# Layer 1 attention of a two-layer cross-attention kernel: undivided probabilities, a ones column in V, scores in two row halves

### Which function is being tuned?

```
q = split_heads(layernorm(x) @ q_w.T + q_b)        # 16 heads of 32
k = split_heads(ctx @ k_w.T + k_b)
v = split_heads(ctx @ v_w.T + v_b)
scores = einsum('bhqd,bhkd->bhqk', q, k) / sqrt(32)
scores = where(mask, -inf, scores)
probs = softmax(scores)
x = x + einsum('bhqk,bhkd->bhqd', probs, v)
x = x + ffn0(layernorm(x))                         # rows quantised, ternary weights
x = x + attention1(layernorm(x)) @ Wo + bo         # 16 heads of 64, no mask
x = x + ffn1(layernorm(x))                         # a 512x512 matrix from a sparse spectrum
```

### What was edited?

- Stage X's probabilities are no longer divided before the values. The exp takes a bias that multiplies them by 256 and gives no sum; all eight X units now take the exp by head.
- V of stage X has 33 columns per head instead of 32: the last one is 1 in the high part and 0 in the low part, so the values' matmul gives the sum. `add_attention` takes the reciprocal of it, multiplies, and adds to the stream. A bank of values now holds one unit (8 heads x 33) instead of 128 tokens and 16 heads.
- Stage X's scores and mask are multiplied in two halves of the array's rows, each with two heads of a group and a bank of its own. K0, Q0 and their biases get the order of heads that this needs, and the mask row is loaded to two partitions.
- The X low parts and the rows of stage W's first pair move to POOL, one low part of Y moves to DVE, and the slot lists are new.

```diff
+HV = H0 + 1
 
-HEADWISE = {("X", 0), ("X", 2), ("X", 4), ("X", 6), ("X", 7), ("Y", 1), ("Y", 3), ("Y", 4), ("Y", 6)}
+HEADWISE = {("X", 0), ("X", 1), ("X", 2), ("X", 3), ("X", 4), ("X", 5), ("X", 6), ("X", 7), ("Y", 1), ("Y", 3), ("Y", 4), ("Y", 6)}
-ROWS_BY_POOL = {(2, 0), (2, 2), (3, 0), (3, 2)}
+ROWS_BY_POOL = {(0, 0), (2, 0), (2, 2), (3, 0), (3, 2)}
-LOW_BY_POOL = {("X", 1), ("X", 4), ("X", 5), ("X", 6), ("X", 7), ("Y", 0), ("Y", 1)}
+LOW_BY_POOL = {("X", 0), ("X", 1), ("X", 2), ("X", 3), ("X", 4), ("X", 5), ("X", 6), ("X", 7), ("Y", 0)}
...
@@ POOL @@
-                if unit_at(g - 1):
+                if unit_at(g - 1) and unit_at(g - 1)[0] == "Y":
                     normalise(*unit_at(g - 1))
...
@@ ACT, exp @@
+                    if stage == "X":
+                        act.activation(bound[:, U % 2, :], mx[:, U % 4, :], ACT.Identity, bias=k["factor"][:, F_LNP:F_LNP + 1],
+                                       scale=k["factor"][:, F_N0:F_N0 + 1]).then_inc(bounded, 1)
...
                     for h in range(8):
                         cols = slice((h % 4) * KEYS, (h % 4 + 1) * KEYS)
+                        total = dict(accum_out=sm[:, U % 4, h:h + 1]) if stage == "Y" else {}
                         ins = act.activation(pr[U % 3][:, h // 4, cols], sc[:, U % 2, h // 4, cols], ACT.Exp, bias=bound[:, U % 2, h:h + 1],
-                                             scale=k["factor"][:, f:f + 1], accum_out=sm[:, U % 4, h:h + 1])
+                                             scale=k["factor"][:, f:f + 1], **total)
...
@@ DVE @@
+            def add_attention(use):
+
+                N, (t, half), b = FILL[use], unit_place("X", use[2]), use[3]
+                heads = wb[:, N % WB, 0:8 * HV].rearrange("p (h e) -> p h e", h=8)
+                r = rsum[:, :].rearrange("p (h u) -> p h u", u=1)
+                dve.wait_ge(bank_full, N + 1)
+                step(dve.reciprocal(r, heads[:, :, H0:HV]))
+                dve.scalar_tensor_tensor(out=attn[:, :].rearrange("p (h d) -> p h d", h=8), in0=heads[:, :, 0:H0], scalar=f[:, F_PV0:F_PV0 + 1],
+                                         in1=r.broadcast_to([P, 8, H0]), op0=ALU.mult, op1=ALU.mult).then_inc(bank_free, 1)
+                o = xs(b)[:, t, half * (D // 2):(half + 1) * (D // 2)]
+                dve.wait_ge(bank_free, N + 1)
+                step(dve.tensor_tensor(o, o, attn[:, :], ALU.add))
+                if half == 1:
+                    last = ln_stats(1, t, b)
+                    if t % 2 == 1:
+                        ln_group(1, t - 1, 2, b, last)
...
                 elif (stage, what) == ("X", "pv"):
-                    add_to(use, f[:, F_PV0:F_PV0 + 1])
-                    residual_stats(1, use)
+                    add_attention(use)
...
-                if unit_at(g - 1):
+                if unit_at(g - 1) and unit_at(g - 1)[0] == "Y":
                     sums(*unit_at(g - 1))
...
@@ PE @@
+                if stage == "X":
+                    row_halves = [(r, slice(r * H1, (r + 1) * H1), sc[:, U % 2, r, 0:GK].rearrange("p (j n) -> p j n", j=4)) for r in range(2)]
+                    for r, rows, o in row_halves:
+                        pe.matmul(o, ones[rows, :], mrow[rows, :, :].broadcast_to([H1, 4, KEYS]), start=True, stop=False,
+                                  skip_group_check=True, tile_position=(r * H1, 0))
+                    for gg in range(2):
+                        for h, h1 in ((0, 0), (0, 1), (1, 0)):
+                            for r, rows, o in row_halves:
+                                ins = pe.matmul(o[:, 2 * gg:2 * gg + 2, :], q0T[rows, h, 2 * half + gg, tok], k0b[rows, 2 * r:2 * r + 2, 2 * half + gg, h1, :],
+                                                start=False, stop=gg == 1 and h == 1, skip_group_check=True, tile_position=(r * H1, 0))
+                    ins.then_inc(scores_full, 1)
+                    return
...
-                for g in range(G):
+                for gg in range(2):
                     for c in range(3):
-                        ins = products(pe, o[:, g * P + c * H0:g * P + (c + 2) * H0], lambda h: prT[0:CH, t, g // 2, h, g % 2, c, :],
-                                       lambda h: v0b[:, c, :, h, g, :], first, g == G - 1 and c == 2, skip=True)
+                        ins = products(pe, o[:, (4 * gg + c) * HV:(4 * gg + c + 2) * HV], lambda h: prT[0:CH, t, half, h, gg, c, :],
+                                       lambda h: v0b[:, c, :, h, 2 * half + gg, :], first, gg == 1 and c == 2, skip=True)
```

More of the change, by code:

```diff
@@ L32 @@
 PS = 256.0
+HV = H0 + 1
 BIG = -1e30
+NS = 18
+FILLS = [[("Z", "f", 0), ("Z", "f", 1)],
+         [("Z", "f", 2), ("Z", "f", 3)],
+         [],
+         [("Y", "pv", 4), ("Y", "pv", 5), ("Y", "pv", 6), ("Y", "pv", 7)],
+         [("X", "pv", 0), ("Z", "out", 0), ("X", "pv", 1)],
+         [],
+         [("Z", "out", 1), ("X", "pv", 2), ("X", "pv", 3)],
+         [],
+         [("Z", "out", 2), ("Z", "out", 3), ("Y", "q", 0), ("Y", "q", 1), ("X", "pv", 4), ("X", "pv", 5), ("Y", "q", 2), ("Y", "q", 3), ("X", "pv", 6)],
+         [("Y", "q", 4)],
+         [("X", "pv", 7), ("Y", "q", 5)],
+         [("Y", "q", 6), ("Y", "q", 7)],
+         [],
+         [("X", "f", 0), ("X", "f", 1), ("W", "q", 0)],
+         [("W", "q", 1), ("W", "q", 2)],
+         [("W", "q", 3)],
+         [("Y", "pv", 0), ("Y", "pv", 1), ("Y", "pv", 2), ("Y", "pv", 3)],
+         [("X", "f", 2), ("X", "f", 3)]]
@@ new lines @@
+UNITS = [("X", 0),
+         ("X", 1),
+         ("X", 2),
+         ("X", 3),
+         ("X", 4),
+         ("X", 5),
+         ("X", 6),
+         ("X", 7),
+         None,
+         None,
+         ("Y", 0),
+         ("Y", 1),
+         ("Y", 2),
+         ("Y", 3),
+         ("Y", 4),
+         ("Y", 5),
+         ("Y", 6),
+         ("Y", 7)]
+OWN = (-1, 0, 1, 7, 8, 9, 10, 11)
+OWN_FILLS = {(-1, 0): [("S", "k0", 0, 0), ("S", "s", 2, 0)], (-1, 1): [("S", "k0", 1, 0), ("S", "k0", 2, 0), ("S", "k0", 3, 0)],
[44 rows of a table added]
@@ new lines @@
+SPLIT = {"X": 2, "Y": 2}
+LOWEST = {"X": 2, "Y": 2}
+TURN = {"X": 2, "Y": 2}
+WHEN = {"DVE with bias WV0": (-1, 1), "DVE maximum WV0": (-1, 0), "DVE split low WK0": (-1, 0), "ACT ln apply first 0": (-1, 0),
+        "ACT split high WV0": (-1, 2), "POOL bias WV0 vb0": (-1, 9), "DVE rows low first 0": (-1, 1), "DVE with bias WQ0": (-1, 1),
+        "DVE maximum WF 0": (-1, 2), "POOL rstd of 0 0 NT 0": (-1, 3), "DVE split low WV0": (-1, 2), "DVE maximum WF 1": (-1, 3),
+        "SP load WK1 0": (-1, 5), "POOL first rows first 0": (-1, 6), "DVE rows low first 1": (-1, 6),
+        "DVE joined maximum WF": (-1, 7), "ACT split high WQ0": (-1, 9), "DVE ternary": (-1, 8), "SP turn first rows": (-1, 10),
+        "POOL first rows first 1": (-1, 9), "ACT ln apply first 1": (-1, 2), "DVE maximum WK1 0": (-1, 8),
+        "SP load WK1 1": (-1, 13), "DVE split low WQ0": (-1, 10), "DVE mask rows": (-1, 14), "DVE factor PV0": (-1, 13),
+        "DVE small factors": (-1, 5), "ACT split high WF 0": (-1, 15), "SP load k 0 0": (-1, 15), "SP keep mask": (-1, 16),
+        "DVE maximum WK1 1": (-1, 16), "DVE with bias WK1": (-1, 17), "ACT split high WF 1": (-1, 17),
+        "DVE spectrum factor": (-1, 15), "DVE split low WF 0": (-1, 16), "DVE split low WF 1": (-1, 17), "SP load v 0 0": (-1, 17),
+        "DVE pads": (-1, 14), "SP load table 2 nsin in": (-1, 14), "ACT split high WK1 0": (0, 2), "DVE split low WK1 0": (0, 3),
[3 rows of a table added]
+        "ACT split high WV1 0": (0, 17), "ACT split high WV1 1": (0, 17), "DVE split low WV1 0": (0, 17),
+        "DVE split low WV1 1": (0, 17), "SP load WQ1 0": (0, 17), "SP load WQ1 1": (0, 17), "DVE maximum WQ1 0": (1, 2),
+        "SP load output biases": (1, 2), "DVE maximum WQ1 1": (1, 3), "DVE with bias WQ1": (1, 3), "SP load WO 0": (1, 6),
+        "SP load x 2": (1, 6), "SP load WO 1": (1, 6), "ACT split high WQ1 0": (1, 6), "ACT split high WQ1 1": (1, 7),
+        "DVE split low WQ1 0": (1, 7), "DVE factor N1": (1, 6), "DVE factor E1": (1, 8), "DVE split low WQ1 1": (1, 8),
+        "SP load k 1 0": (1, 9), "SP load k 0 2": (1, 15), "DVE joined maximum WO": (1, 10), "DVE maximum WO 1": (1, 9),
+        "DVE maximum WO 0": (1, 10), "DVE clear values": (1, 11), "DVE clear keys": (1, 10), "ACT split high WO 0": (1, 14),
[5 rows of a table added]
@@ L228, in groups_at @@
     for stage, what, n, b in SLOT_DRAINS[g]:
-        if (stage, what) == ("X", "pv") and n % 2:
-            out.append((1, n - 1, 2, b))
+        if (stage, what) == ("X", "pv") and n % 4 == 3:
+            out.append((1, n // 2 - 1, 2, b))
         if (stage, what) == ("X", "f") and n % 2:
@@ L473, in split_parts @@
             n = ND * D
+            if name in ("WK0", "WQ0"):
+                v = src[0].rearrange("p (k r g i) -> p r k g i", k=2 * ND, r=2, g=2)
+                hi, lo = (t.rearrange("p (k g r i) -> p r k g i", k=2 * ND, g=2, r=2) for t in (hi, lo))
```

(202 more changed lines are left out.)

172 lines of the change are left out of this document (85 added, 87 removed), and 139 rows, old and new, of tables (OWN_APPLY, OWN_BIAS, OWN_FILLS, OWN_LOWER).

### What does the profiler show before the change?

One profiled execution on the slowest core, in us unless ns is written; L12 is line 12 of the kernel. 1 busy time (PEld: TensorE's weight loads), 2 busy tenths in 40 slices (PEclk: granted clock), 3 DMA queues, 4 the chain that ended last, 5 costly groups with the idle time before them and its releaser, 6 DMA issues.

```text
span 1037.5 us, 17964 instructions
## 1 busy us (share of the span) xinstructions
PE 897.2 (86%) x6236; PEld 495.0 (48%) x6236; DVE 835.0 (80%) x1451; ACT 648.9 (63%) x1808; POOL 579.0 (56%) x588
## 2 busy tenths in 40 slices
PE   0799798978679988998899899989999998799587
PEld 0447574544335544554445445545554454444343
DVE  7997869799887898789978997899788968845724
ACT  2538853676865696669666966796578746525710
POOL 3306664543654678467747774776478636715513
PEclk9999999988889999999999999999999999899989
DMA  8871669594757566847593858485857554622605
GB/s 290 144 174 29 129 137 158 159 226 94 139 85 150 83 127 109 196 74 134 104 201 68 151 99 194 80 146 100 186 95 132 106 132 82 123 41 65 115 8 162
DMA packets 352904, 130.39 MB, mean 126 GB/s; under 512 B 333487, under 2 KB 342640, under 8 KB 349999
## 3 DMA queue, kind: packets, MB, share of 16 engines
q1 hardware_dynamic: 352815, 129.25, 61.0%
HBM read 33.57 MB, written 15.96 MB: 48 GB/s over the span
## 4 chain that ended last, share of the span: by engine, by line
PE 36%; DVE 27%; ACT 11%; POOL 10%; DMA 7%; issue 6%; SPq 3%; ACTq 0%; DVEq 0%; POOLq 0%
PE wb L264 10%; PE wb L265 10%; PE wb L266 10%; ACT pr L1039 5%; DMA prT<-ph 4%; POOL pr L885 3%; DVE xh L1320 3%; PE wb L1581 3%; DVE ph L1402 3%; DVE parts L1117 2%; ACT xh L1064 2%; DVE mx L1382 2%; DVE xr L1336 2%; POOL xr L911 2%; POOL xn L900 2%
## 5 line engine op out<-in xcount | busy, mean ns | idle before, releaser
L885 POOL TENSOR_TENSOR pr<-pr,sm 128x616 f32<-128x616 f32 x128 | 177.8, 1389 | 225.9 <-DVE sm L1397 225.9
L1039 ACT ACTIVATE pr<-scores,bound,factor 128x77 f32<-128x77 f32 x576 | 230.5, 420 | 8.5 <-POOL ph L890 2.1
L264 PE MATMUL wb<-xT,wq_hl 128*128 128x512 f16 (+1 forms) x400 | 151.5, 379 | 15.5 <-DMA xT<-xh 8.2
L265 PE MATMUL wb<-xT,wq_hl 128*128 128x512 f16 (+1 forms) x400 | 151.4, 378 | 0.0
L266 PE MATMUL wb<-xT,wq_hl 128*128 128x512 f16 (+1 forms) x400 | 151.2, 378 | 0.0
L1052 ACT ACTIVATE ph<-pr 128x618 f16<-128x618 f32 x128 | 93.5, 731 | 46.6 <-POOL pr L885 33.2
L1039 ACT ACTIVATION_READ_ACCUMULATOR pr<-scores,bound,factor 128x1 f32 x576 | 119.5, 207 | 0.0
L264 PE MATMUL wb<-wo_hl,qc 128*128 128x512 f16 x276 | 105.6, 383 | 5.5 <-DVE x L1336 3.2
L266 PE MATMUL wb<-wo_hl,qc 128*128 128x512 f16 x276 | 105.6, 383 | 0.0
L265 PE MATMUL wb<-wo_hl,qc 128*128 128x512 f16 x276 | 105.6, 383 | 0.0
L1320 DVE TENSOR_TENSOR xh<-xn,xh 128x1024 f16<-128x1024 f32 x48 | 76.9, 1601 | 22.7 <-ACT xn L1067 9.4
(11 more groups left out here) (232 smaller groups left out, 2443.0 us busy)
## 6 DMA issues: line engine op xcount, KB each, us to landing
xr<-in_x SPq DMA_DIRECT2D x6, 1024.0 KB, 5.9
out_x<-xr SPq DMA_DIRECT2D x5, 1024.0 KB, 5.1
xr<-in_wk SPq DMA_DIRECT2D x3, 1024.0 KB, 6.9
xr<-in_wq SPq DMA_DIRECT2D x3, 1024.0 KB, 10.2
xr<-in_wv SPq DMA_DIRECT2D x3, 1024.0 KB, 5.7
k1b<-scr_k SPq DMA_DIRECT2D x16, 154.0 KB, 4.3
scr_k<-k1b SPq DMA_DIRECT2D x7, 308.0 KB, 5.9
x<-in_x SPq DMA_DIRECT2D x2, 1024.0 KB, 7.3
```

The source lines that it names most:

```text
L264: pe.matmul(out, lhs(0), rhs(0), start=start, stop=False, **kw)
L265: pe.matmul(out, lhs(0), rhs(1), start=False, stop=False, **kw)
L885: pool.tensor_tensor(v, v, s, ALU.mult).then_inc(probs_ready, 1)
L1039: ins = act.activation(pr[U % 3][:, h // 4, cols], sc[:, U % 2, h // 4, cols], ACT.Exp, bias=bound[:, U % 2, h:h + 1], scale=k["factor"][: ...
```

### How fast was the old version?

| | before |
|---|---|
| median of 3 runs | 1035.89 us (1034.89 to 1038.7) |
| the profiled execution's span | 1037.5 us |
| PE busy | 897.2 us (86%) |
| DVE busy | 835.0 us (80%) |
| ACT busy | 648.9 us (63%) |
| POOL busy | 579.0 us (56%) |
| mean granted TensorE clock | 0.967 |

### What was expected?

The prediction took PE to set the pace, with DVE close behind: 1036 less 33, less 1 or 2 for shorter waits, stated as 1001 to 1003 us. It predicted 1002 us, 984 to 1024 in 8 cases of 10.

### What happened to the run time?

New time over old: 1.0378, so slower.

The changed kernel took 1077.68 us (1074.42 to 1079.7) where the kernel before took 1036.63. The ratio is 1.0378, with a 95% interval of 1.0351 to 1.0406. The profiled execution's span grew from 1037.5 to 1071.7 us.

The account below looks back on a forecast made before the run.

Parts of the forecast that it names:

- PE sets the pace, what leaves PE comes off the end: Middle of the run: PE, busy 92 of 100 us, bounds it; its savings shorten the run if DVE gives up as much.
- Row halves overlap: Layer 1's scores on PE: with full overlap a unit takes about 0.53 us, not 1.07; 64 units give back 34 us.
- Some 4 us less per batch: DVE: loses sums, some subtractions and low parts, gains reciprocal, product and add per unit; net some 4 us less per batch.
- ACT changes little: ACT, with 27 us and more to spare of every 100 us in the middle, was said to change little.
- Setup and tail keep most of their length: Start and end of the run: most of their length was said to stay; no size given.
- The strongest way to the other side: Row halves don't overlap, DVE's three dependent steps hold banks, PE waits about 1 us per batch: 1044 us; slower given 0.04.

### Why was the prediction wrong?

The prediction was 1002 us, and the kernel took 1077.7. The main cause is that the change sped up an engine that did not set the pace and loaded, or made wait, those that did. In parts of the ratio 1.0378: the row halves of layer 1's scores alone give 1.0039; with the undivided attention added and the schedule left as it was, it is 1.0193; the new schedule makes it 1.0378. The part of the attention is DVE's division: with that left out and the old schedule, the kernel took 1034.8 us instead of 1056.1. These parts are those of one order of steps, since lists and sets act on each other.

- **"PE sets the pace, what leaves PE comes off the end": the step that failed.** PE was busy for 92 of 100 us in the middle at full clock, and that was taken for the pace. With the row halves alone PE was busy for 24 us less in all and the kernel took 1041.6 us against 1038.6 on the same chip; a batch of the middle took 102.3 us, where it had taken 101.6. The waits of PE for DVE, ACT and DMA were short but in every batch, and took up what PE had saved: from 300 to 800 us they grew from 38.4 to 55.0 us. A share of 92% doesn't tell a pace-setter from an engine that is nearly always in time.
- **Row halves overlap: right.** The unit's start-to-start time was put at 0.53 us and measured at 0.65, where it was 1.07. The saving was 27 us of PE's time and not 34, and worth nothing.
- **"Some 4 us less per batch" for DVE: mis-sized.** DVE's busy time rose, from 835.0 to 842.3 us, about 1 us per batch. The reciprocal, the product and the add of a unit measured 0.19, 0.48 and 0.68 us in the middle, 10.8 us per batch. The add takes 0.43 us when POOL is idle; the mean is higher because every add of over 0.6 us ran beside an operation of POOL. DVE's quantising grew in the same way, four groups of it from 26.2 to 50.4 us over the run, where POOL's additions of biases now stand beside them. By an estimate from these rows the two together are some 39 us, or 5 us per batch, as much as lies between the forecast and the measurement (32 us less and 7 us more over 8 batches): the operations were counted about right, and how long they take beside POOL was left out. With the old schedule, the division lies on the chain of work that ended last: to leave it out takes off 21 us. With the new schedule, it hardly does: 4 us.
- **"ACT changes little": right in its sum and wrong for the path.** ACT's busy time went from 648.9 to 660.3 us. But all eight units of layer 1 now take eight exps by head, one unit behind the other, and PE's waits for exps grew from 4.5 to 23.4 us in 500 us. The new lists do a part of that: with them and the old sets, where three of the eight units take their exp whole, these waits were 21.0 us. With one exp of a constant per unit the kernel took 1061.3 us, so that these exps are worth 16 us.
- **The new schedule: not priced at all.** It costs 1.9% for the same computation, ratio 1.0378 against 1.0193 with the slot lists, the places and the sets (which units take the exp by head, and what POOL takes over) of the kernel before. Crossed with the old one, its lists with the old sets gave 1084.2 us and its sets with the old lists 1107.0, both old 1056.1. "Setup and tail keep most of their length" put both at no change: that held for the tail (161.8 and 161.9 us) and missed for the setup, where 19 of the 34 us between the two profiles are lost, before the ternary matmuls of batch 2 (counted from 0). To put back the start-up's lists alone (1081.1 us) or the places of POOL's bias additions alone (1085.8 us) gained nothing; the latter shortened DVE's quantising by 18 us and brought DVE as many waits for POOL. Which entries cost the time was not found; lists and sets work as pairs.
- **The strongest way to the other side** named DVE's three dependent steps per unit, at 1044 us with row halves that don't overlap. The engine was the right one for the old schedule, its size was far too small (21 us for the division alone, where 1 us per batch was said), and the halves did overlap.

The forecast's own sum, 1036 less 33 less 1 or 2, comes to 1001 or 1002 us and not to 1003; nothing hangs on that.

A lower clock came on top of the waits. In the profiled executions the granted TensorE clock was 0.967 before, 0.964 to 0.968 with the old lists and sets, and 0.930 to 0.951 with new lists or new sets. From 594 to 598 us of the changed kernel it was 0.74 in the mean, so a part of it at the lower level of 1.2 GHz, and PE had waited twice just ahead:

```profile
593.79 0.24 PE L306 MATMUL scores<-k1b,qc 128*128 128x154 f16 x1 [1.82 <-ACT pr L1133]
...
594.49 0.23 PE L307 MATMUL scores<-k1b,qc 128*128 128x154 f16 x1
594.55 0.23 PE L308 MATMUL scores<-k1b,qc 128*128 128x154 f16 x1
596.51 0.29 PE L306 MATMUL scores<-k1b,qc 128*128 128x154 f16 x1 [1.73 <-DVE qc L1432]
...
597.49 0.33 PE L308 MATMUL scores<-k1b,qc 128*128 128x154 f16 x1
597.62 0.33 PE L306 MATMUL scores<-k1b,qc 128*128 128x154 f16 x1
```

The same matmuls start 0.07 us apart before the second wait and 0.13 us behind it. Not every wait is followed by that: behind one of 2.60 us that ended at 519.00 us the granted clock stayed at 1.00. That the idle time brings the lower clock fits these rows and was not tested by itself, nor how much of the 41 us is the clock's.

### What carries over to other kernels?

A busy share of nine tenths is no proof of a pace-setter: run the saving alone first, and look whether it turns into idle time. Work that moves between engines in a kernel of fixed slots is to be priced on the engine whose drain frees the banks, with all of its small dependent operations, with what POOL does beside them, and with how many of them stand in a row. A new schedule is a change of its own with a price of its own, and its lists and its assignment of work to engines are to be timed together, since either half alone can be worse than both.

### What did the runs show of the hardware?

DVE's tensor_scalar operations on two columns took 1.1 to 1.2 us while POOL added two SBUF tensors, and 0.17 to 0.23 us when it didn't. The timeline of the changed kernel, DVE and POOL:

```profile
599.71 2.48 POOL L990 TENSOR_TENSOR x<-x,bf_b 128x512 f32<-128x512 f32 x2
...
599.92 1.08 DVE L1405 TENSOR_SCALAR amax<-amax 128x2 f32<-128x2 f32 x1
...
601.04 1.19 DVE L1406 TENSOR_SCALAR cscale<-amax,factor 128x2 f32<-128x2 f32 x1
...
602.16 2.50 POOL L990 TENSOR_TENSOR xr<-xr,bo_b 128x512 f32<-128x512 f32 x2
...
602.33 1.12 DVE L1408 TENSOR_SCALAR ascale<-ascale 128x2 f32<-128x2 f32 x1
```

The DVE operations from 599.92 and 601.04 end at 601.0 and 602.2, about where each of POOL's first two additions ends (half of 2.48 us after 599.71, and all of it). By the Trainium skill's page "SBUF — State Buffer", section "Who interferes with whom", such operations of DVE can take the pair of ports that it shares with GpSimd, and whoever comes second is blocked for the whole instruction of the other; the trace agrees (0.17 us against 1.08 for the same operation), and with POOL's additions in other slots two of the three two-column operations fell back to 0.17 and 0.23 us in the mean, while the third (`ascale`) stayed at 0.65.

DVE's add of 256 columns with both inputs in SBUF shows the same. Its 64 executions in the changed kernel take 0.65 us in the mean and 0.43 in the median: the 29 that no operation of POOL overlaps take 0.42 or 0.43 us, and all 23 of over 0.6 us, up to 1.52, overlap one. The add that starts at 469.48 us, for instance, takes 1.25 us, and POOL's low part that started at 469.13 ends at 470.45. A mean of a group hides this; the median and the longest show it.
